# Graph attention in fp32: mask writes, left-over exponentials, value products and the output buffer are reordered

**Profile.** One profiled execution on the slowest core, in us unless ns is written; L12 is line 12 of the kernel. 1 busy time (PEld: TensorE's weight loads), 2 busy tenths in 40 slices (PEclk: granted clock), 3 DMA queues, 4 the chain that ended last, 5 costly groups with the idle time before them and its releaser, 6 DMA issues.

```text
span 669.5 us, 13160 instructions
## 1 busy us (share of the span) xinstructions
PE 643.9 (96%) x3799; PEld 373.0 (56%) x3799; DVE 523.2 (78%) x1448; ACT 572.7 (86%) x1080; POOL 555.1 (83%) x532
## 2 busy tenths in 40 slices
PE   8987999999999999999999999999999999999798
PEld 8653655555555555555555555656565555545354
DVE  4977878888797888878788887888888778778522
ACT  4468999999898999989999998989999898989652
POOL 5227998989988898998989899998989899687982
PEclk9999999999999999999999999999999999999999
DMA  7541643646534364552536464353545434244502
GB/s 228 126 96 54 157 106 98 158 112 163 123 90 117 92 163 112 152 131 88 131 91 158 111 171 116 92 129 84 158 112 143 112 104 96 75 127 111 143 18 79
DMA packets 61062, 79.12 MB, mean 118 GB/s; under 512 B 9152, under 2 KB 35904, under 8 KB 60992
## 3 DMA queue, kind: packets, MB, share of 16 engines
q1 hardware_dynamic: 60992, 78.29, 45.2%
HBM read 19.01 MB, written 8.39 MB: 41 GB/s over the span
## 4 chain that ended last, share of the span: by engine, by line
PE 81%; ACT 6%; issue 4%; DVE 3%; POOL 2%; DMA 2%; SPq 1%; ACTq 0%; POOLq 0%
PE ps_attn L519 17%; PE ps_prob L573 15%; PE ps_job L630 9%; PE ps_max L495 8%; PE ps_job L647 7%; PE ps_prob L569 6%; PE ps_job L640 6%; PE ps_max L573 4%; PE ps_max L532 4%; ACT probsT L879 3%; PE ps_max L602 2%; DVE masked_out L725 2%; DMA stacks<-parts 2%; POOL sums L432 2%; PE ps_job L461 1%
## 5 line engine op out<-in xcount | busy, mean ns | idle before, releaser
L725 DVE CUSTOM_DVE_ANT_0 masked_out<-ps_max,mask 128x512 f32<-128x512 f32 x512 | 323.5, 683 | 26.9 <-PE ps_max L495 26.8
L432 POOL TENSOR_TENSOR sums<-sums,probsT 128x512 f32<-128x512 f32 x248 | 310.3, 1295 | 0.5 <-ACT probsT L879 0.4
L879 ACT ACTIVATE probsT<-ps_prob 128x512 f32<-128x512 f32 x384 | 225.5, 592 | 35.3 <-PE ps_prob L573 29.2
L432 POOL TENSOR_TENSOR sums<-probsT 128x512 f32<-128x512 f32 x128 | 160.8, 1290 | 79.5 <-ACT probsT L879 79.5
L573 PE MATMUL ps_prob<-stacks 98*128 98x512 f32 x384 | 170.3, 444 | 3.6 <-ACT ps_prob L892 3.5
L519 PE MATMUL ps_attn<-probsT,v_sb 128*32 128x512 f32 x1024 | 136.5, 605 | 0.9 <-DVE attnT L792 0.9
L573 PEld LDWEIGHTS ps_prob<-stacks 98*128 98x128 f32 x384 | 72.1, 188 | 114.8 <-ACT ps_prob L892 77.3
L892 ACT ACTIVATE ps_prob<-maskT 128x512 f32<-128x512 f32 x213 | 127.7, 599 | 2.9
L879 ACT ACTIVATE probsT<-ps_max 128x512 f32<-128x512 f32 x128 | 76.4, 597 | 6.2 <-PE ps_max L573 0.9
L892 ACT ACTIVATE ps_max<-maskT 128x512 f32<-128x512 f32 x122 | 72.2, 592 | 7.8 <-DVE row_max L725 7.8
L495 PE MATMUL ps_max<-parts 32*128 32x512 f32 x512 | 68.6, 493 | 10.2 <-ACT probsT L879 7.3
(11 more groups left out here) (118 smaller groups left out, 917.5 us busy)
## 6 DMA issues: line engine op xcount, KB each, us to landing
stacks<-parts SPq DMA_DIRECT2D x384, 128.0 KB, 2.4
y<-in_x_dram SPq DMA_DIRECT2D x16, 512.0 KB, 4.0
out_dram<-y SPq DMA_DIRECT2D x32, 256.0 KB, 2.5
x_in<-in_x_dram SPq DMA_DIRECT2D x15, 512.0 KB, 3.9
adj_raw<-in_adj_dram SPq DMA_DIRECT2D x1, 1024.0 KB, 7.8
stacks<-max_rows SPq DMA_DIRECT2D x64, 8.0 KB, 1.8
x_in<-in_x_dram SPq DMA_DIRECT2D x4, 128.0 KB, 2.1
wq_raw<-in_L_gnn_Wq_dram SPq DMA_DIRECT2D x1, 256.0 KB, 3.8
```

Source lines behind the costliest of these rows:

```text
L432: pool.tensor_tensor(sums[g][:, j, :], first, probsT[k][:, j, :], ALU.add).then_inc(added, 1)
L725: dve.tensor_tensor_reduce(masked_out[i % 2][:, :], ps_max[j][:, :], mask[:, t, :], 1.0, -3e38, ALU.add, ALU.max, row_max[n % DT][:, j, t: ...
L879: act.activation(probsT[k][:, j, :], bank_of(q)[:, :], ACT.Exp).then_inc(probs_ready, 1)
```

**Timings so far.**

| what | value |
|---|---|
| median of 3 runs (range) | 672.86 us (671.66 to 672.95) |
| the profiled execution: its time, its span | 671.27 us, 669.5 us |
| TensorE matmul busy | 643.9 us, 96% |
| VectorE busy | 523.2 us, 78% |
| ScalarE busy | 572.7 us, 86% |
| GpSimd busy | 555.1 us, 83% |
| share of TensorE in the chain that ended last | 81% |
| one maximum of VectorE, `masked_out<-ps_max,mask`, mean of 512 | 683 ns |
| one exponential of ScalarE, `probsT<-ps_prob`, mean of 384 | 592 ns |

**Reference program.**

```python
h = jnp.maximum(_layernorm(x, axis=-1), 0.0)
q = (h @ Wq + bq).reshape(b, n, H, HD)
k = (h @ Wk + bk).reshape(b, n, H, HD)
v = (h @ Wv + bv).reshape(b, n, H, HD)
scores = jnp.einsum('bqhd,bkhd->bhqk', q, k) / jnp.sqrt(jnp.float32(HD))
scores = scores + (1.0 - adj)[None, None, :, :] * -1000000000.0
attn = jax.nn.softmax(scores, axis=-1)
out = jnp.einsum('bhqk,bkhd->bqhd', attn, v).reshape(b, n, d)
x = x + out @ Wo + bo
```

**Change tried.**

- `exponential(s - 1, 3)` comes ahead of `high_part`, `take_v` and the first mask write in ScalarE's slot.
- ScalarE writes the second mask in slots 2, 3 and 7 as well (in slot 0 the matmul stays); in slots 2, 3 and 7 VectorE writes the first mask, at the end of the slot before. The number of ScalarE's writes stays the same.
- VectorE's `maximum(s, 0)` comes ahead of `low_part`, but for slot 2 and the start.
- In slot 2 `attend` comes ahead of `quad`; in slot 3 `turn_h` comes behind `job(s, 1)`.
- GpSimd makes one of three additions in group 0; TensorE sums the rest by twelve matmuls in place of four.
- The output tile `y` has two buffers; the statistics of the layer norm move to other slots.

```diff
+    VECTOR_FIRST = (2, 3, 7)
+    SCALAR_SECOND = (1, 2, 3, 4, 5, 6, 7)
-    SCALAR_SECOND = (1, 4, 5, 6)
+    VALUES_LEAD = (2,)
...
-        y = sb("y", [P, TT, D])
+        y = [sb(f"y{i}", [P, TT, D]) for i in range(2)]
...
+        def by_vector(q):
+            return not by_matrix(q) and q % G == 0 and q // G % SLOTS in VECTOR_FIRST
...
-            if b < 4:
-                return [None, [-8] * TT, [2] * TT, [3, 3, 4, 4]][b]
-            return [SLOTS * (b - 4) + i for i in (6, 7, 7, 8)]
+            if b < 5:
+                return [None, [-8] * TT, [2] * TT, [3, 3, 4, 4], [6, 6, 7, 8]][b]
+            return [SLOTS * (b - 4) + i for i in (3, 4, 4, 8)]
...
+        def added_blocks(n):
+
+            return TT - 1 if 0 < n < GROUPS - 1 else 1
...
-                wait(sp, stored, 32 * b)
-                sp.dma_start(y[:, :, :], x_tiles[b]).then_inc(res_loaded, 16)
+                wait(sp, stored, 32 * (b - 1))
+                sp.dma_start(y[b % 2][:, :, :], x_tiles[b]).then_inc(res_loaded, 16)
...
-                for k in range(1, TT if n < GROUPS - 1 else 2):
+                for k in range(1, added_blocks(n) + 1):
...
-                    wait(pe, added, adds(n, TT - 1, G - 1))
+                    last = added_blocks(n)
+                    wait(pe, added, adds(n, last, G - 1))
+                    wait(pe, probs_ready, (n + 1) * TT * G)
                     guest(s, 3)
-                    for j in range(G):
-                        mm = pe.matmul(ps_max[3][j * HD:(j + 1) * HD, :], ones[:, :], sums[n % DT][:, j, :],
-                                       start=True, stop=True)
+                    for k in range(last, TT):
+                        for j in range(G):
+                            of = sums[n % DT] if k == last else probsT[k]
+                            mm = pe.matmul(ps_max[3][j * HD:(j + 1) * HD, :], ones[:, :], of[:, j, :],
+                                           start=(k == last), stop=(k == TT - 1))
...
-                    wait(pe, seeded, seeds(q))
+                    wait(pe, seeded_first if by_vector(q) else seeded, seeds(q))
...
-                quad(s)
-                attend(s)
+                if s % SLOTS in VALUES_LEAD:
+                    attend(s)
+                    quad(s)
+                else:
+                    quad(s)
+                    attend(s)
...
-                turn_h(s)
+
+                late = s >= 0 and s % SLOTS == H_AT
+                if not late:
+                    turn_h(s)
                 job(s, 1)
                 turn_maxima(s)
+                if late:
+                    turn_h(s)
...
+            def seed_first(s):
+
+                q = s * G
+                if not 0 <= q < GROUPS * TT * G or not by_vector(q):
+                    return
+                wait(dve, probs_ready, bank_user(q) + 1)
+                dve.tensor_scalar(bank_of(q)[:, :], maskT[:, q // G % TT, :].bitcast(fp32), MASK_SCALE, None,
+                                  ALU.mult).then_inc(seeded_first, 1)
...
-                low_part(s)
                 n = group_summed(s)
-                maximum(s, 0)
+
+                if s % SLOTS in VALUES_LEAD or s < 0:
+                    low_part(s)
+                    maximum(s, 0)
+                else:
+                    maximum(s, 0)
+                    low_part(s)
...
                 low_h(s)
+                seed_first(s + 1)
                 layer_norm(s)
...
+                exponential(s - 1, 3)
                 high_part(s)
                 take_v(s)
                 seed(s, 0)
-                exponential(s - 1, 3)
                 seed(s, 1)
```

More of the change, by code:

```diff
@@ L47, in gnn_attention @@
     SUMS_BEHIND = 5
+    VECTOR_FIRST = (2, 3, 7)
+    SCALAR_SECOND = (1, 2, 3, 4, 5, 6, 7)
+    SCALAR_FOURTH = (1, 5)
     SCALAR_SOON = (1, 4, 5, 6)
-    SCALAR_FOURTH = (1, 5)
-    SCALAR_SECOND = (1, 4, 5, 6)
+    VALUES_LEAD = (2,)
     WARM_UP = 68
@@ L165, in gnn_attention @@
         seeded = sem("seeded")
+        seeded_first = sem("seeded_first")
         scores_done = sem("scores_done")
@@ L229, in by_matrix @@
                     or s >= SLOTS * B - MAX_AHEAD)
+        def by_vector(q):
+            return not by_matrix(q) and q % G == 0 and q // G % SLOTS in VECTOR_FIRST
         def seeds(q):
-            return sum(not by_matrix(i) for i in range(q + 1))
+            return sum(not by_matrix(i) and by_vector(i) == by_vector(q) for i in range(q + 1))
         def group_summed(s):
@@ L289, in maxima @@
             return (s + MAX_AHEAD) * G + max_order(s).index(j) + 1
+        def added_blocks(n):
+            return TT - 1 if 0 < n < GROUPS - 1 else 1
         def adds(n, k, j):
-            return (n * (TT - 1) + k - 1) * G + j + 1
+            return (sum(added_blocks(i) for i in range(n)) + k - 1) * G + j + 1
         block = ctx.enter_context(nc.Block())
@@ L351, in store @@
                 tiles = slice(2 * n, 2 * n + 2)
-                sp.dma_start(out_tiles[b][:, tiles, :], y[:, tiles, :]).then_inc(stored, 16)
+                sp.dma_start(out_tiles[b][:, tiles, :], y[b % 2][:, tiles, :]).then_inc(stored, 16)
             load_x(2)
@@ L376, in _ @@
                 tiles = slice(2 * n, 2 * n + 2)
-                sp.dma_start(out_tiles[B - 1][:, tiles, :], y[:, tiles, :]).then_inc(stored, 16)
+                sp.dma_start(out_tiles[B - 1][:, tiles, :], y[(B - 1) % 2][:, tiles, :]).then_inc(stored, 16)
             sp.wait_ge(stored, 32 * B)
@@ L436, in residual @@
                 pool.wait_ge(c_ready, 1)
-                pool.tensor_tensor(y[:, :, :], y[:, :, :],
+                rows = y[b % 2]
+                pool.tensor_tensor(rows[:, :, :], rows[:, :, :],
                                    c_row[:, :].unsqueeze(1).to_broadcast([P, TT, D]), ALU.add).then_inc(res_ready, 1)
@@ L754, in take_out @@
                 wait(dve, res_ready, b + 1)
-                dve.tensor_tensor(y[:, 2 * n:2 * n + 2, :], ps_job[:, :].rearrange("p (t n) -> p t n", n=D),
-                                  y[:, 2 * n:2 * n + 2, :], ALU.add).then_inc(job_taken[j], 1)
+                rows = y[b % 2][:, 2 * n:2 * n + 2, :]
+                dve.tensor_tensor(rows, ps_job[:, :].rearrange("p (t n) -> p t n", n=D), rows, ALU.add).then_inc(job_taken[j], 1)
             def take_last(t):
@@ L761, in take_last @@
                     dve.wait_ge(res_ready, B)
-                dve.tensor_tensor(y[:, t, :], last_bank[t][:, :D], y[:, t, :], ALU.add).then_inc(last_taken, 1)
+                rows = y[(B - 1) % 2][:, t, :]
+                dve.tensor_tensor(rows, last_bank[t][:, :D], rows, ALU.add).then_inc(last_taken, 1)
             def low_h(s):
@@ L877, in exponential @@
                 if j == 0 and n > 0:
-                    wait(act, added, adds(n - 1, max(k, 1), G - 1))
+                    wait(act, added, adds(n - 1, min(max(k, 1), added_blocks(n - 1)), G - 1))
+                if j == 0 and n == 1 and k > 1:
+                    act.wait_ge(sums_done, 1)
                 act.activation(probsT[k][:, j, :], bank_of(q)[:, :], ACT.Exp).then_inc(probs_ready, 1)
@@ L883, in seed @@
                 q = s * G + j
-                if not 0 <= q < GROUPS * TT * G or by_matrix(q):
+                if not 0 <= q < GROUPS * TT * G or by_matrix(q) or by_vector(q):
                     return
```

**Forecast.** TensorE, 96% busy with matmuls, was taken to bound the kernel. From 672.9 us, about 19 us of gains and 14 us of added waits gave 668 us, 8 times in 10 between 656 and 678 us.

**After the run.** New time over old: 1.0147, so slower.

The changed kernel takes 682.05 us (median of 4 runs, 681.45 to 683.37) against 672.35 us for the kernel before (median of 4 runs, the three behind 672.86 us among them); the ratio is 1.0147, with a 95% interval from 1.0128 to 1.0167. It is slower by 9.7 us, and lies 4 us above the upper end of the range.

What follows compares the result with a forecast made beforehand.

Steps and rivals of the forecast that it cites:

- the other side of the sum: Gains in TensorE's list: 10 us from mask matmuls, 7.3 us in slot 2, 1.5 us in group 0, together about 19 us.
- TensorE bounds the kernel: Whole kernel: TensorE's matmuls busy 96% of the span, so matmul time removed and new waits in its list count.
- 45 mask matmuls less give 10 us: Three mask matmuls a graph fall away over 15 graphs, each costing 0.22 us: 10 us gained.
- Value products ahead of the rough scores in slot 2 hide a wait of 7.3 us: Slot 2: value products placed first hide the wait for the third exponential, 7.3 us over the run.
- Group 0 gives 1.5 us: Group 0: the wait of up to 3.5 us for GpSimd's sums goes, against eight more matmuls at 2 us.
- The late low part costs 0.3 us in slots 7, 0 and 3, 14 us: Projection chain, three slots in 15 graphs: low part ends about 0.3 us later and TensorE waits, 13.5 us, not quite all expected.
- Slot 0's first mask write comes late: Slot 0: first mask write 0.6 us later behind exponential and high part; counted only in the 680 us case.
- the strongest case for the other side: Late low part and slot 0's mask write cost 0.45 us in four slots, 27 us: 680 us; slower by over 0.2%: 0.30.
- VectorE's mask writes have room: VectorE's list: its mask write has room; VectorE is 78% busy; no cost put in the sum.
- The second output buffer: Output tile: the second buffer touches nothing on the path; no gain or cost in the sum.

**Why the prediction was wrong.**

The measured time is 682.05 us, 9.7 us above the kernel before; 668 us was forecast, with 678 us as the upper end. Slots are the eight pieces of work that repeat for each graph; a slot's length is the mean of twelve graphs.

The main cause: a left-over exponential ahead in ScalarE's list and a maximum ahead in VectorE's list make TensorE wait in three slots of eight (0, 3 and 7). With only these two orders put back the kernel takes 668.41 us, 13.6 us less than the 682.05 of the full change, and less than the kernel before. A projection's result goes from TensorE through ScalarE (high part) and VectorE (low part) before its bank is free for the next projection, and that chain had hardly any slack: the next projection started 1.77 us into the slot, 0.15 us after the low part's end. In slot 0 the exponential delays the first mask write as well, and the first exact score waits for that. The Trainium skill says that ScalarE's and VectorE's queues are strict FIFO and that matmuls start in program order (PSUM — Partial Sum Buffer, Engine vs sequencer instructions); the traces agree, in slot 7 of the full change no matmul runs between the end of the first score at 355.45 and the projection at 355.68, although later score tiles stand behind it in the list.

This cost stood in the forecast's sum at 14 us. What failed is the other side of the sum, 19 us of gains of which about 10 came (the estimate at the end of this section), and a cost of about 6 us on top, of which nothing stood in it. Step by step:

- **TensorE bounds the kernel.** True of the kernel before, 81% of the chain that ended last. But the forecast took from it that a matmul taken away is time gained.
- **45 mask matmuls less give 10 us.** Failed. With only the masks moved the kernel took 672.29 us against 672.46. In slots 2 and 7 the third score tile waits for a mask write that ScalarE makes behind an exponential and that ends no sooner than before; in slot 7 it starts only 0.06 us sooner (3.12 against 3.18 us into the slot). In slot 3 transposes wait 0.26 us for a maximum. These waits had been hidden by the matmul. Where the change also moved the transposes, slot 3 got shorter, by 0.18 us in the full change and by 0.44 us (5.01 against 5.45) once the two orders were put back. Over 15 graphs 0.44 us are 6.6 us, the largest gain of the change. The masks alone gave none of it, the transposes alone were not tried, and the forecast had nothing for them.
- **Value products ahead of the rough scores in slot 2 hide a wait of 7.3 us.** Failed, and this is the largest miss. That wait fell to 1.5 us, but the products wait for VectorE's normalisation instead, 0.55 us each time and 7.8 us in all. Slot 1, with the wait at its end, is 0.15 us longer, 2.3 us over 15 graphs. With the products put back behind the rough scores, and the layer norm's statistics in their old slots, it returned to 5.43 us, and slot 2 kept its 4.48 us.
- **Group 0 gives 1.5 us.** Of the right sign: the first graph's slot with GpSimd's sums went from 9.1 to 8.1 us, 1.0 us. It was not tried by itself, and without this part the slot took 10.5 us with only the masks moved and 12.1 us with only the exponential ahead, so other parts of the change act on it too.
- **The late low part costs 0.3 us in slots 7, 0 and 3, 14 us.** The chain was right, the size near in sum and partly by luck. The three slots are 0.20, 0.48 and 0.26 us longer than with both orders put back, 0.94 us a graph, 14 us. The forecast derived the delay from the maximum alone. With only the exponential put back, the projection started 0.20 us late in all three slots, since 0.15 us between the low part's end and the projection had been free, which the forecast did not take off its 0.3 us; the low part itself ended 0.30 us late in slots 7 and 0, as forecast. The kernel took 676.6 us, 8.2 us more than with both put back. The rest, 5.5 us, is the exponential's. With the low part put back and the exponential left ahead the time was 682.1 us, unchanged. The two act side by side on one chain and the later one counts, so neither removal shows what both are worth.
- **Slot 0's first mask write comes late.** The prediction named this only as the strongest case for the other side, and it happened: the first score moved from 1.47 to 1.95 us into the slot. It is the same delay as slot 0's projection, not one more. With only the exponential ahead, in the kernel before, slot 0 grew by 0.49 us and the kernel took 689.63 us.
- **VectorE's mask writes have room.** Held: they are in the run of 668.41 us, and with the masks alone moved no slot of the loop got longer.
- **The statistics' new slots** were not costed at all. Two of them now stand ahead of the maximum that the column sums of slot 5 wait for: +0.26 us a graph, about 4 us. With statistics and slot 2 both put back the ratio fell from 1.0147 to 1.0061, 5.8 us.

So the orders cost 14 us and the statistics and the value products about 6. The loss is 9.7 us, so the rest of the change must have given about 10 us; this is an estimate from the balance, not a run. The second output buffer was not tried by itself; no row puts it on the path.

**What to carry to other kernels.**

A matmul taken out of a full TensorE list gives only what the next wait behind it leaves: go down TensorE's list to the next tile that needs another engine, and ask how long before its start that engine had finished. Here that was hardly any time, and 45 matmuls less gave nothing. Before moving work ahead in an engine's list, look for the chain that starts at that place and ends in the same bank's next use; if the trace shows it ending just as TensorE arrives, most of the delay of its end becomes a wait of TensorE (in slot 7 the low part ended 0.47 us later and the projection started 0.37 us later). When two engines of one chain are reordered at once, undo both as well as each: one alone may show nothing.

**What the runs showed of the hardware.**

- The matmul behind a wait was followed by the next one later than usual. In slot 7 of the kernel after, the projection's first matmul started at 355.68 and the next one at 356.02, 0.34 us later; unhindered, the same pair in the kernel before started 0.24 us apart (311.11 and 311.35), and so it was in all twelve graphs. The first one is recorded with 0.51 instead of 0.41 us. The cause is not shown: the first score behind the value products had 0.34 us too (310.77 to 311.11), with no wait recorded.
- The same write of a mask of 128x512 into a `ps_prob` bank took 0.68 us on VectorE (mean of 45) and 0.61 us on ScalarE (mean of 213).
- From the low part's recorded end (355.62) to the start of the matmul that waited for it (355.68) 0.06 us passed.
